# Splitting a long value product around a score tile and moving two projections to the start of a unit

## The diff under test

The long value product ("z", 1) is made in two parts. The part over key blocks 0 to 3, now called "za", is made at step 2; the part over blocks 4 to 7 at step 3, so that score tile 5 is made between them (it was all at step 4). The two first projections of the next unit go from steps 2 and 3 to steps 0 and 1, and in exchanged order (first k, then q). In odd units the value projections 2 and 3 go from steps 6 and 7 to steps 3 and 6. In the list of the last unit both parts stay at step 4. The waits of the engines that empty the banks follow; what GpSimd does is as before.

```diff
--- before.py
+++ after.py
@@ -35,10 +35,10 @@
 AX = mybir.AxisListType
 
 
-PIECES_EVEN = [(0, "wo", 0), (1, "wo", 1), (2, "proj", 0), (3, "proj", 1), (4, "z", 1), (5, "z", 0),
+PIECES_EVEN = [(0, "wo", 0), (0, "proj", 0), (1, "wo", 1), (1, "proj", 1), (2, "za", 1), (3, "z", 1), (5, "z", 0),
                (6, "wo", 2), (6, "proj", 2), (7, "proj", 3), (7, "wo", 3)]
-PIECES_ODD = [(0, "v", 0), (1, "v", 1), (2, "proj", 0), (3, "proj", 1), (4, "z", 1), (5, "z", 0),
-              (6, "v", 2), (6, "proj", 2), (7, "proj", 3), (7, "v", 3)]
+PIECES_ODD = [(0, "v", 0), (0, "proj", 0), (1, "v", 1), (1, "proj", 1), (2, "za", 1), (3, "z", 1), (3, "v", 2), (5, "z", 0),
+              (6, "proj", 2), (6, "v", 3), (7, "proj", 3)]
 PIECES = [PIECES_EVEN, PIECES_ODD]
 
 
@@ -46,7 +46,7 @@
                 (6, "h1", 7), (6, "proj", 2), (7, "proj", 3)]
 
 
-PIECES_END = [(2, "h2", 0), (3, "h2", 1), (4, "z", 1), (5, "z", 0), (5, "router", 0),
+PIECES_END = [(2, "h2", 0), (3, "h2", 1), (4, "za", 1), (4, "z", 1), (5, "z", 0), (5, "router", 0),
               (6, "h2", 2), (6, "h2", 3), (7, "wo", 0), (7, "wo", 1)]
 
 NORM1_BANKS = 2 * KC * BATCH
@@ -63,8 +63,8 @@
 
 def numbered(pieces):
 
-    others = [p for p in pieces if p[1] != "z"]
-    return [(None if p[1] == "z" else others.index(p), p) for p in pieces]
+    others = [p for p in pieces if p[1] not in ("za", "z")]
+    return [(others.index(p) if p in others else None, p) for p in pieces]
 
 
 def pieces_of(first, last, u):
@@ -559,7 +559,7 @@
 
         def target(i, u, what, k):
 
-            if what == "z":
+            if what in ("za", "z"):
                 return (i, u) if k == 0 else before_unit(i, u)
             if what == "proj":
                 return next_unit(i, u)
@@ -609,7 +609,7 @@
 
         def proj_target(u, k):
 
-            return [(0, 0, q_half[0]), (1, 0, k_first[u % 2]), (1, 1, k_second), (0, 1, q_half[1])][k]
+            return [(1, 0, k_first[u % 2]), (0, 0, q_half[0]), (1, 1, k_second), (0, 1, q_half[1])][k]
 
 
 
@@ -847,7 +847,15 @@
                                            cut(w_o, slice(None), h, slice(None)), h == 0, h == 1)
                     last.then_inc(S["wo_psum"], 1)
 
-                def attend_values(bank, i, u, c):
+                def attend_part(bank, i, u, c, part, blocks):
+                    head = u % 2
+                    for k in part:
+                        q0 = max(0, k - HT * c) * P
+                        last = product(bank[:, q0:HALF], cut(vals[u // 2], slice(None), k, slice(head * DH, (head + 1) * DH)),
+                                       [pT[c][:, k, n, q0:HALF] for n in range(2)], k == 0, k == blocks - 1)
+                    return last
+
+                def attend_first(bank, i, u, c):
 
                     b, head = divmod(u, 2)
                     for slot in range(SLOTS):
@@ -855,11 +863,14 @@
                     wait(pe, S["z_lo"], z_to(*before_unit(i, u), c))
                     if (head, c) == (0, 0):
                         wait(pe, S["v_lo"], v_to(i, b, 3))
-                    blocks = HT * (c + 1)
-                    for k in range(blocks):
-                        q0 = max(0, k - HT * c) * P
-                        last = product(bank[:, q0:HALF], cut(vals[b], slice(None), k, slice(head * DH, (head + 1) * DH)),
-                                       [pT[c][:, k, n, q0:HALF] for n in range(2)], k == 0, k == blocks - 1)
+                    return attend_part(bank, i, u, c, range(HT), HT * (c + 1))
+
+                def attend_values(bank, i, u, c):
+
+                    if c == 0:
+                        last = attend_first(bank, i, u, c)
+                    else:
+                        last = attend_part(bank, i, u, c, range(HT, QT), QT)
                     last.then_inc(S["z_psum"], 1)
 
                 def norms(i):
@@ -893,7 +904,7 @@
                     pe.wait_ge(S["squared"], n + 1)
                     router(nc, logits_in(bank), full[n], square[n], raw_r, ones).then_inc(S["logits_first"], 1)
 
-                MAKE = {"proj": project, "v": values, "wo": out_project, "z": attend_values, "h1": transpose_h1,
+                MAKE = {"proj": project, "v": values, "wo": out_project, "za": attend_first, "z": attend_values, "h1": transpose_h1,
                         "h2": transpose_h2, "router": route}
 
                 def pair(i, first, last):
@@ -903,9 +914,9 @@
                         if first and (u, q) == (1, 0):
                             pe.wait_ge(S["h1_lo"], NORM1_BANKS - EARLY)
                         for n, what, k in pieces:
-                            if what != "z":
+                            if n is not None:
                                 bank_free(pe, i, u, n, first, last)
-                            elif not last and (u, k) == (NORMS_AT[0], 0):
+                            elif not last and (u, what, k) == (NORMS_AT[0], "z", 0):
                                 wait(pe, S["bound_chain"], 4 * i + 1)
                             MAKE[what](bank_of(n, k), *target(i, u, what, k), k)
                         if not last and (u, q) == NORMS_AT:
@@ -945,6 +956,7 @@
                     pair(i, False, False)
                 pair(PAIRS - 1, False, True)
 
+                attend_first(z_bank[1], PAIRS - 1, UNITS - 1, 1)
                 attend_values(z_bank[1], PAIRS - 1, UNITS - 1, 1)
                 for k in range(2, 4):
                     pe.wait_ge(S["wo_last"], k - 1)
@@ -967,7 +979,7 @@
                     kind, _, dst = proj_target(u, k)
 
                     wait_apart(act, act_spare, (S["proj_psum"], proj_to(i, u, k)),
-                               (S["scores"], [tiles_to(i, u - 1, HT - 1), tiles_to(i, u - 2, QT - 1),
+                               (S["scores"], [tiles_to(i, u - 2, QT - 1), tiles_to(i, u - 1, HT - 1),
                                               tiles_to(i, u - 1, QT - 1), tiles_to(i, u - 1, QT - 1)][k]))
                     nc.scalar.activation(dst[0][:, :], bank[:, :], ACT.Identity,
                                          bias=bias_of(kind, i, u % 2)).then_inc(S["proj_hi"], 1)
@@ -1219,7 +1231,7 @@
                         if first and (u, q) == (1, 0):
                             dve.wait_ge(S["h1_lo"], NORM1_BANKS - EARLY)
                         for n, what, k in pieces:
-                            if what != "wo" or last and u == UNITS - 1:
+                            if what in TAKE and (what != "wo" or last and u == UNITS - 1):
                                 TAKE[what](bank_of(n, k), *target(i, u, what, k), k)
                         if not last and (u, q) == NORMS_AT:
                             bound(i)
```

## The program it belongs to

```python
h = layernorm(x) * (1 + ca) + sa
q = einsum('bpd,hde->bphe', h, W_Q) + b_Q      # k and v likewise
scores = where(causal, einsum('bqhe,bkhe->bhqk', q, k) / sqrt(128), -100000)
z = einsum('bkhe,bhqk->bqhe', v, softmax(scores))
x = x + ga * (einsum('bqhe,hed->bqd', z, W_O) + b_O)
h = layernorm(x) * (1 + cb) + sb
x = x + gb * sum_e combine[:, e] * (h @ Wa[e] @ Wb[e])    # top 2 of 8 experts
```

## Baseline

| | before |
|---|---|
| median of 3 runs | 1038.4 us |
| the profiled execution | 1038.75 us, span 1036.3 us |
| mean granted TensorE clock | 0.975 |
| PE busy | 938.3 us, 91% |
| DVE busy | 822.2 us, 79% |
| ACT busy | 484.5 us, 47% |
| POOL busy | 533.2 us, 51% |
| PE, 390 to 510 us | 112.95 us of 120 |
| DVE, 390 to 510 us | 97.56 us of 120 |

### Its profile

How to read it: one execution, slowest core, us unless ns; L and a number is a source line. 1 busy time by engine, 2 the same in 40 slices (tenths; PEclk the granted TensorE clock), 3 DMA queues, 4 the chain that set the end, 5 groups by cost and what they waited for, 6 DMA issues and landing times. The chain is left out here.

```text
span 1036.3 us, 20025 instructions
## 1 busy us (share of the span) xinstructions
PE 938.3 (91%) x5441; PEld 742.0 (72%) x5441; DVE 822.2 (79%) x2178; ACT 484.5 (47%) x953; POOL 533.2 (51%) x723
## 2 busy tenths in 40 slices
PE   6889998999999999998999899989998996888997
PEld 5777776776777777776777677767776775667886
DVE  7698887887788778887888688878878889768676
ACT  2465554544454445454554455545544444333432
POOL 2156645564555455554646455645564557345534
PEclk9899999999999999999999999999999998799999
DMA  5255455546444445445444544454447553520001
GB/s 173 58 90 94 89 131 93 92 92 125 96 91 92 89 113 100 87 86 123 97 86 91 126 95 92 85 125 91 92 91 137 124 93 72 90 71 1 22 21 41
DMA packets 322100, 94.79 MB, mean 91 GB/s; under 512 B 312432, under 2 KB 318704, under 8 KB 321904
## 3 DMA queue, kind: packets, MB, share of 16 engines
q1 hardware_dynamic: 322032, 94.08, 43.9%
HBM read 16.42 MB, written 2.10 MB: 18 GB/s over the span
## 5 line engine op out<-in xcount | busy, mean ns | idle before, releaser
L682 POOL TENSOR_SCALAR halves<-probs,inv_sum 128x128 f16<-128x128 f32 (+7 forms) x256 | 216.1, 844 | 401.9 <-issue 237.6
L963 ACT ACTIVATE probs<-s_tile,neg_max 128x128 f32<-128x128 f32 (+7 forms) x256 | 189.3, 739 | 218.3 <-DVE neg_max L1075 217.6
L1120 DVE SCALAR_TENSOR_TENSOR halves<-probs,inv_scaled,halves 128x128 f16<-128x128 f32 (+7 forms) x256 | 245.1, 958 | 8.9 <-POOL inv_scaled L684 8.6
L790 PE MATMUL s_tile<-k_hi,q_hi 128*128 128x512 f32 (+3 forms) x384 | 140.4, 366 | 24.7 <-ACT probs L963 24.2
L1071 DVE TENSOR_REDUCE m_rest<-s_tile 128x1 f32<-128x128 f32 (+6 forms) x224 | 153.1, 683 | 0.0
L790 PE MATMUL z_bank<-pT,v_hi 128*128 128x512 f16 (+3 forms) x384 | 127.1, 331 | 12.2 <-DMA pT<-halves 6.2
L791 PE MATMUL s_tile<-k_lo,q_hi 128*128 128x512 f32 (+3 forms) x384 | 134.6, 351 | 0.0
L792 PE MATMUL s_tile<-k_hi,q_lo 128*128 128x512 f32 (+3 forms) x384 | 133.9, 349 | 0.0
L1068 DVE CUSTOM_DVE_ANT_0 s_tile<-s_tile,mask 128x128 f32<-128x128 f32 x256 | 74.5, 291 | 68.1 <-PE s_tile L792 57.8
L791 PE MATMUL z_bank<-pT,v_hi 128*128 128x512 f16 (+3 forms) x384 | 126.7, 330 | 0.0
L790 PE MATMUL p_bank<-h_hi,w_qkv_hi 128*128 128x512 f32 x256 | 106.3, 415 | 20.1 <-POOL w_qkv_lo L706 10.2
(11 more groups left out here) (227 smaller groups left out, 2161.1 us busy)
## 6 DMA issues: line engine op xcount, KB each, us to landing
pT<-halves SPq DMA_TRANSPOSE x512, 2.6
raw<-in_wqkv SPq DMA_DIRECT2D x7, 768.0 KB, 4.9
raw<-in_wo SPq DMA_DIRECT2D x8, 256.0 KB, 2.8
out<-acc SPq DMA_DIRECT2D x3, 512.0 KB, 3.0
acc<-in_x SPq DMA_DIRECT2D x2, 512.0 KB, 5.1
wm<-in_wmod SPq DMA_DIRECT2D x1, 1024.0 KB, 9.1
acc<-in_x SPq DMA_DIRECT2D x1, 1024.0 KB, 11.4
x_first<-in_x SPq DMA_DIRECT2D x1, 1024.0 KB, 6.8
```

Of the source, the lines that this page charges most:

```text
L682: pool.tensor_scalar(halves[s][:, 0, 0:q + 1, :], probs[s][:, 0:(q + 1) * P].rearrange("p (k n) -> p k n", n=P), inv_sum[:, s:s + 1], P_SC ...
L790: mm(dst, a[0], b[0], start=start, stop=False)
L963: nc.scalar.activation(probs[s][:, 0:w], s_tiles[q % 2][:, 0:w], ACT.Exp, bias=neg_max[:, s:s + 1], scale=SCALE, accum_out=row_sum[:, s:s ...
L1120: v.scalar_tensor_tensor(out=halves[s][:, 1, 0:q + 1, :], in0=probs[s][:, 0:(q + 1) * P].rearrange("p (k n) -> p k n", n=P), scalar=inv_sc ...
```

## Expected

TensorE, 93% busy, was taken to bound the attention stage. Per pair, 3.2 + 5.8 - 4 = 5 us at most, taken as 3.5, times 7.5 pairs: 26 us more, 1064 us, between 1036 and 1082.

## Measured

New time over old: 1.0684, so slower.

| | before | after |
|---|---|---|
| median | 1038.87 us (4 runs, 1038.29 to 1047.67) | 1112.74 us (4 runs, 1111.79 to 1114.82) |
| ratio to before | | 1.0684, 95% interval 1.0642 to 1.0725 |
| span of the profiled execution | 1036.3 us | 1110.9 us |
| one turn of the pair loop | 105.79 us | 115.95 us |
| of it, PE idle | 7.03 us | 15.48 us |

The change makes the kernel 6.8% slower by this ratio, which is not the quotient of the two medians; those lie 74 us (7.1%) apart. It was forecast slower, at 1064 us and at most 1082. One turn of the loop over the pairs is taken from one wait for w_qkv_lo to the next (444.64 to 550.43 us before, 479.50 to 595.45 after); it grew by 10.2 us: 8.45 us more idle time and 1.7 us more busy time for the same matmuls.

A forecast was written before the change was run, and what follows sets the result against it.

The forecast's parts named there:

- the two losses: On TensorE, per pair of heads: 3.2 us more waiting for the weight split, 5.8 us before the short value products.
- the 4 us of waits given back: On TensorE, per pair: the 2.37 us exponential wait, about 0.7 us of a second and 1 us for v_lo go.
- the clock: TensorE's matmuls in the attention stage: left as they are, so only the short waits could change; no term for slower matmuls.
- the 1.5 us taken off the sum: The sum of 5 us per pair at most was taken as 3.5 us, for engine slack that could not be seen.
- The wait for the weight split grows by 3.2 us.: First projection in a pair's last unit: its wait for GpSimd's w_qkv_lo grows from 1.45 to about 4.7 us.
- The short product waits 5.8 us for its transposed tile.: Short value product, waiting for transposed tile 3: 0.7 us in even units, about 2.2 in odd, two of each per pair.
- The way to the other side: Splits and transposes come earlier, both losses vanish, only the 4 us per pair stays: about 1010 to 1020 us; faster 0.23.

## Afterwards

### Why the prediction was right in direction and too small in size

The forecast was slower, at 1064 us, between 1036 and 1082; 1112.7 us were measured. The main cause is that the two moves bring TensorE to work whose operands are not ready, and take away other TensorE work that had run in the meantime (the cover): TensorE stood idle 15.5 us per turn of the loop over the pairs instead of 7.0. Two losses were shown. First, in a pair's last unit the next pair's first projection now waits 4.4 us, and not 1.4, until GpSimd has split its weights; with the two projections of that unit alone put back, the kernel took 1080.0 us instead of 1112.7. Second, the long value product now lies ahead of score tile 6 instead of behind it; with both of its parts one step later on top of that, the kernel took 1054.6 us. With both moves undone it took 1.0004 times the time of before.

The direction was right, and so were the two losses by name. The steps that failed are the 4 us of waits given back, of which 1.0 came, the clock, which was put at nothing and took 1.7 us, and the 1.5 us taken off the sum. With the two losses, together 0.4 us larger than forecast, they make up the difference between the 3.5 us per pair that were forecast and the 10.2 measured, but for rounding.

Point by point, per pair of heads:

- **The wait for the weight split grows by 3.2 us.** It grew from 1.4 to 4.4 us, 3.0. Right, though the work that ends at 439.93, ahead of the moved projection, is the first value projection and not a value product. Not in the sum was the clock behind it, and this step failed: only the waits could change, the prediction said, as the matmuls stay the same. Before the change a 512-column matmul of the projection behind this wait came every 0.23 us, after it every 0.43 us. The granted clock was 0.50 from 480 to 482 us, which is 1.2 GHz in place of 2.4, and 0.84 to 0.86 over the 10 us behind each of five split waits; outside these waits and stretches it was 1.00 from 380 to 860 us. Putting back the last unit's two projections gave 1.3 us per pair beside the wait. The Trainium skill, "TensorE: Matmul & The Clock Gate", section "HAM oscillation — how this bites in real kernels", says that a loop whose gaps let the clock fall pays half-speed matmuls behind every gap; the trace agrees for the 4.4 us wait, with the numbers above.
- **The short product waits 5.8 us for its transposed tile.** Measured 6.4 us. The total was close, but the shares were not, so its closeness is in part luck: even units were forecast 0.7 us and took 1.6, odd ones 2.2 (its own figures, 8.2 less 5.9, give 2.3) and took 1.6. In the even unit half_lo ended 2.3 us after score tile 5 (2.5 forecast) and the product started 6.1 us after it (5.1 forecast for the landing): SyncE issued that DMA 1.0 us after half_lo was there, its queue issuing back to back at 1.4 us per DMA. In the odd unit the landing at 8.3 us was as forecast (8.2), but TensorE itself arrived 0.7 us later, 0.5 of it by waiting for an exponential held up behind the value projection. The Trainium skill, "Perfetto Trace Analysis", section "DMA Instruction — HWDGE (DVE, Sync)", says that the profiled span of such an instruction covers its issue and not the movement of the data. The trace agrees: the issue is 1.2 us long, and the product starts 2.7 to 2.8 us after the issue starts.
- **The exponential, v_lo and like waits give back 4 us.** This step failed. The waits named did go: the 2.37 us after the loop's turn, 0.71 us of a second, 1.0 us for v_lo and 0.8 us for z_lo. But new ones came: the exponential wait was 3.1 us and is 2.5 (0.5, 0.5 and 1.55 us, ahead of score tile 7), and a 1.2 us wait for k_lo came at step 1, with 0.4 us more for q_lo. Net 1.0 us, not 4. The new ones stand behind three things. The two of 0.5 us are in the odd units, where the exponential of tile 5 comes behind the copy of the value projection now at step 3. The one of 1.55 us is in a pair's third unit, where VectorE computes a bound for the next pair (571.46 to 574.01) ahead of the maximum of tile 5 (574.58). That chain stood there before too (it ended at 528.26), and no such wait came, with a projection and the long product still to run before score tile 7. The 1.2 us one is for the bank of a projection that k_lo has still to empty; with the value projections back at steps 6 and 7, and the last unit's two projections at steps 2 and 3, it was gone. Common to the landing waits and to the wait of 1.55 us is the lost cover. From the end of score tile 5 to the next unit's score tile 0 TensorE had 10.3 us of work (447.15 to 457.42), and has 6.1 us now in an even unit (518.98 to 526.64, less the landing wait). VectorE takes from 519.28 to 527.82, 8.5 us, for three maxima, three half_lo and one copy there, 0.9 us of it waiting for score tile 6.
- **"I take 3.5 us" of 5, for slack unseen.** This step failed too: the 5 us of the sum had been worked out from rows, and nothing in the rows spoke for taking 1.5 off. Measured: 3.0 + 6.4 - 1.0 = 8.4 us of waits, and 1.7 us of slower matmuls, 10.2 us in all, over a little more than 7 pairs.
- **The way to the other side (all losses vanish, since the unit is more even).** Nothing of it was seen: both losses came in full, 3.0 and 6.4 us. The step with the most TensorE work, step 4 (448.80 to 454.33), was not idle time for the others: VectorE was busy from 451.02 to 454.09 with half_lo of tile 3, the maximum of tile 6 and half_lo of tile 4, before it stood idle for 2.0 us.

The waits are not a sum of independent prices: a wait that goes need not give its length back, as my first theory behind the result had assumed. With the long product put back whole the landing waits fell from 6.4 to 0.5 us per pair, and the kernel still took 1105.1 us. In even units score tiles 4 and 5 then had nothing between them, new waits of about 3.2 us came, and the matmuls of a turn took 0.7 to 3.4 us more, with the split wait still there. With the short product moved behind score tile 0 the landing waits vanished, and the time rose to 1126.2 us, as the product had been the cover for the exponential, for which TensorE then waited 7.4 us per pair instead of 2.5. The losses of the two moves do not add up either: the projections moved alone cost 6.1%, the split alone 5.7%, both 6.8%. That they overlap because both take work away from ahead of the wide score tiles fits these runs; no run isolates it. The value projections, the third part of the change, cost nothing measurable without the two moves, and 1.4 us per pair on top of them (1072.2 us against 1080.0).

What stays open: with the last unit's projections back and the split one step later, 1.1% is left, 0.6 to 1.4 us of landing wait in each unit among it. How much of that is SyncE's queue and how much VectorE's half_lo was not settled; in the changed kernel, one DMA per tile in place of two shortened the wait ahead of the short product in the even units by 0.2 to 0.3 us and lengthened it in the odd ones by 0.6, at 1135.1 us in all. Open too is when shorter waits bring the clock down: with the two projections back in all units (1100.9 us) the split wait was 1.4 us, and the granted clock still fell to 0.50 behind a 2.4 us wait for an exponential in one turn, and not in the turn before it.

### What to carry to other kernels

Before moving work of the busiest engine to even out its steps, add up what it has between a producer and each consumer of a cross-engine chain (here from score tile 5 to its use two tiles on, and to the transposed tile), against the chain's own length in the rows; work beside the widest tiles is cover, not congestion. When a wait is removed by moving work, ask what that work was covering where it stood: per wait, count the cover that the moved work takes away and the cover that it brings. And where losses have been worked out from rows, do not shrink their sum for slack that no row shows.

### What the runs showed of the hardware that was not expected

- In a turn of the changed kernel SyncE takes 1.1 to 1.3 us to issue a transposing DMA (median 1.2 us, over score tiles of one to eight blocks), and back to back it issues one every 1.4 us. Two per score tile make 64 issues per turn: 77 us at 1.2 us each, or, as an estimate at 1.4 us each, 90 of the turn's 116 us, against VectorE's 84 us busy. This queue appears in no busy share of the profile.
- With twice the blocks in one DMA the median from issue to landing rose from 2.6 to 3.3 us, and in one turn the issues took 1.2 to 2.3 us, 1.3 in the median.
- A wait of 4.4 us on TensorE was followed by matmuls at half clock each time, at a price that varied. Over the 10 us behind it the granted clock was 0.84 to 0.86 in the changed kernel, 0.73 to 0.74 with one DMA per tile, and 0.86 or 0.74 with the long product whole. Against the 99.2 us that a turn's matmuls took with a split wait of 1.4 us (last unit's projections back), they took 1.3, 3.8, and 2.0 or 4.7 us more. The 4.7 us are not all due to that wait: in that turn the clock was also 0.83 from 740 to 750 us, 38 us behind it.
- Shorter waits can be followed by half clock too. With the long product whole the granted clock was 0.50 from 742 to 744 us, behind waits of 1.2, 0.6 and 1.4 us within 7 us; with the two projections back in all units it was 0.50 from 616 to 618 us, behind one of 2.4 us. With waits of at most 1.9 us, five of 1.6 to 1.7 us in every turn among them, it was 1.00 throughout (last unit's projections back, 380 to 860 us).
